# Count bursts of 48, 48 and 32 rows with four count banks, and fewer filler products at the start

## The edit

Tiles 0 and 1 keep their bursts of 32 rows in steps of 11, 11 and 10. From tile 2 on a tile is counted in three bursts of 48, 48 and 32 rows, in steps of 12 rows (the last one 8), and the blocks in which VectorE writes the one-hot rows are cut to match (48, 48, 32 instead of 64, 32, 32). The bursts of the loop stand behind 14, 25 and 34 first-layer products instead of 19, 26, 30 and 34; the transpose is behind the first and the second layer ahead of the second burst, as before. A fourth PSUM bank holds counts. It comes from `fin`: the last 113 classes of the second layer are now written into the free half of the tile's bank of `acc`, so the output addition is made in two parts, and the first layer that uses this bank again waits for it. Ahead of tile 0's last burst stand five fillers instead of eight. ScalarE converts weight chunk 4 ahead of its bits of tile 0's last two bursts instead of behind them. In the last tile the transpose of the tile before stands behind 20 products instead of 26.

```diff
--- before.py
+++ after.py
@@ -19,12 +19,13 @@
 
 
 
-COUNT_SLOTS = 3
-STEPS = [(burst + lo, burst + hi) for burst in range(0, TILE, 32) for lo, hi in ((0, 11), (11, 22), (22, 32))]
-COUNT_STEPS = len(STEPS)
-BURSTS = COUNT_STEPS // COUNT_SLOTS
+
+COUNT_SLOTS = 4
+EARLY_BURSTS = [[(burst + lo, burst + hi) for lo, hi in ((0, 11), (11, 22), (22, 32))] for burst in range(0, TILE, 32)]
+BURSTS = [[(lo, min(lo + 12, TILE)) for lo in range(burst, min(burst + 48, TILE), 12)] for burst in range(0, TILE, 48)]
 FIRST_BLOCKS = [(0, 32), (32, 64), (64, 96), (96, 118), (118, 128)]
-BLOCKS = [(0, 64), (64, 96), (96, 128)]
+SECOND_BLOCKS = [(0, 64), (64, 96), (96, 128)]
+BLOCKS = [(0, 48), (48, 96), (96, 128)]
 
 
 
@@ -36,16 +37,31 @@
 LEFT_TILES = range(1, TILES - 1)
 
 
-HI_BEFORE = [19, 26, 30, 34]
+HI_BEFORE = [14, 25, 34]
 WARM_UP = 14
-KEEP_WARM = 8
-
-assert len(HI_BEFORE) == BURSTS and TILES % 2 == 0
-assert LEFT == 8 and CHUNK_HI * CHUNKS == HI and 11 * HI <= BANK
+
+KEEP_WARM = [8, 8, 5]
+
+assert len(HI_BEFORE) == len(BURSTS) and TILES % 2 == 0
+assert LEFT == 8 and CHUNK_HI * CHUNKS == HI and 12 * HI <= BANK
 
 
 def blocks_of(t):
-    return FIRST_BLOCKS if t == 0 else BLOCKS
+    return (FIRST_BLOCKS, SECOND_BLOCKS)[t] if t < 2 else BLOCKS
+
+
+def bursts_of(t):
+    return EARLY_BURSTS if t < 2 else BURSTS
+
+
+def steps_of(t):
+    return [step for burst in bursts_of(t) for step in burst]
+
+
+def steps_until(t, row=TILE - 1):
+
+    earlier = sum(len(steps_of(u)) for u in range(t))
+    return earlier + 1 + [lo <= row < hi for lo, hi in steps_of(t)].index(True)
 
 
 def blocks_until(t, row):
@@ -102,7 +118,12 @@
         wrap_psum = digit_bank[0:IDS, TILE:2 * TILE]
         id_psum = digit_bank[0:IDS, 2 * TILE:3 * TILE].bitcast(i32)
         acc = ctx.enter_context(nc.psum_tensor("acc", [TILE, 2 * BANK], f32))
-        fin = ctx.enter_context(nc.psum_tensor("fin", [P, 2 * BANK], f32))
+        fin = ctx.enter_context(nc.psum_tensor("fin", [P, BANK], f32))
+
+        def products_psum(t, part):
+
+            lo, hi = BANKS_OF_CLASSES[part]
+            return fin[:, lo:hi] if part == 0 else acc[:, t % 2 * BANK + D:t % 2 * BANK + D + hi - lo]
 
         hT_psum = [acc[:, half * BANK:half * BANK + D].rearrange("p (c b) -> p c b", c=D_HALVES)
                    for half in range(2)]
@@ -172,7 +193,7 @@
 
             def turn_left_bits(t):
 
-                sp.wait_ge(bits_ready, (t + 1) * COUNT_STEPS)
+                sp.wait_ge(bits_ready, steps_until(t))
                 sp.dma_start(left_dram[:, :], bits[0:LEFT, t % 2, HI - 1, :].bitcast(f32)).then_inc(left_stored, 16)
                 n = LEFT_TILES.index(t)
                 sp.wait_ge(left_stored, 16 * (n + 1))
@@ -281,7 +302,7 @@
                     if n == 0:
                         dve.wait_ge(digits_ready, t)
 
-                    dve.wait_ge(counted, (t - 1) * COUNT_STEPS + hi // 32 * COUNT_SLOTS)
+                    dve.wait_ge(counted, steps_until(t - 1, hi - 1))
                 rows = slice(t * TILE + lo, t * TILE + hi)
                 for digits, at, width in ((lows, 0, LO), (highs, LO, HI)):
                     if t == 0 and n == 0 and digits is highs:
@@ -308,8 +329,9 @@
                 dve.wait_ge(fin_ready, t + 1)
                 if t >= 2:
                     dve.wait_ge(y_stored[t % 2], (t // 2) * 16)
-                nc.vector.tensor_tensor(y[:, t % 2, :], fin[:, 0:CLASSES], b2_s[:, :], ALU.add)\
-                    .then_inc(y_ready, 1)
+                for part, (lo, hi) in enumerate(BANKS_OF_CLASSES):
+                    last = nc.vector.tensor_tensor(y[:, t % 2, lo:hi], products_psum(t, part), b2_s[:, lo:hi], ALU.add)
+                last.then_inc(y_ready, 1)
 
             dve.wait_ge(const_made, 1)
             nc.vector.tensor_copy(digit_bank[:, 0:LO // 2].bitcast(i32), digit[:, :].bitcast(i32))\
@@ -368,16 +390,15 @@
                 nc.scalar.activation(w_parts[:, chunk(c), 0, :], w1_s[:, chunk(c), :], ACT.Copy)\
                     .then_inc(w_high_ready, 1)
 
-            def to_bits(t, step):
-                lo, hi = STEPS[step]
-                act.wait_ge(counted, t * COUNT_STEPS + step + 1)
-                if step == 0 and t >= 2:
+            def to_bits(t, lo, hi):
+                act.wait_ge(counted, steps_until(t, lo))
+                if lo == 0 and t >= 2:
                     act.wait_ge(acc_ready, t - 1)
                     if t - 2 in LEFT_TILES:
                         act.wait_ge(left_landed[t % 2], 16 * (LEFT_TILES.index(t - 2) // 2 + 1))
                 nc.scalar.activation(
                     bits[:, t % 2, :, lo:hi],
-                    counts[:, step % COUNT_SLOTS, 0:(hi - lo) * HI].rearrange("p (b k) -> p k b", k=HI),
+                    counts[:, (steps_until(t, lo) - 1) % COUNT_SLOTS, 0:(hi - lo) * HI].rearrange("p (b k) -> p k b", k=HI),
                     ACT.Sign).then_inc(bits_ready, 1)
 
             def take_high(t):
@@ -397,8 +418,8 @@
                 last.then_inc(hT_ready, 1)
 
             def burst_to_bits(t, burst):
-                for step in range(burst * COUNT_SLOTS, (burst + 1) * COUNT_SLOTS):
-                    to_bits(t, step)
+                for lo, hi in bursts_of(t)[burst]:
+                    to_bits(t, lo, hi)
 
             def load_left(n):
 
@@ -415,9 +436,9 @@
             split_high(2)
             burst_to_bits(0, 1)
             split_high(3)
+            split_high(4)
             burst_to_bits(0, 2)
             burst_to_bits(0, 3)
-            split_high(4)
             for c in range(5, CHUNKS - 1):
                 split_high(c)
             burst_to_bits(1, 0)
@@ -433,7 +454,7 @@
             act.wait_ge(small_landed, 3 * 16)
             for t in range(TILES):
                 take_high(t)
-                for burst in range(BURSTS):
+                for burst in range(len(BURSTS)):
                     if t + 2 < TILES:
                         burst_to_bits(t + 2, burst)
                     if burst == 0:
@@ -448,14 +469,14 @@
         def _(pe):
             def count(t, burst):
                 made = 0
-                for step in range(burst * COUNT_SLOTS, (burst + 1) * COUNT_SLOTS):
-                    if blocks_until(t, STEPS[step][1] - 1) > made:
-                        made = blocks_until(t, STEPS[step][1] - 1)
+                for lo, hi in bursts_of(t)[burst]:
+                    if blocks_until(t, hi - 1) > made:
+                        made = blocks_until(t, hi - 1)
                         pe.wait_ge(hot_ready, made)
-                    if t * COUNT_STEPS + step >= COUNT_SLOTS:
-
-                        pe.wait_ge(bits_ready, t * COUNT_STEPS + step - COUNT_SLOTS + 1)
-                    lo, hi = STEPS[step]
+                    step = steps_until(t, lo) - 1
+                    if step >= COUNT_SLOTS:
+
+                        pe.wait_ge(bits_ready, step - COUNT_SLOTS + 1)
                     for r in range(lo, hi):
                         last = nc.tensor.matmul(counts[:, step % COUNT_SLOTS, (r - lo) * HI:(r - lo + 1) * HI],
                                                 hot[:, r, 0:LO], hot[:, r, LO:LO + HI], start=True, stop=True)
@@ -468,9 +489,11 @@
             def first_layer(t, lo, hi):
                 half = t % 2
                 if lo == 0:
-                    pe.wait_ge(bits_ready, (t + 1) * COUNT_STEPS)
+                    pe.wait_ge(bits_ready, steps_until(t))
                     if t >= 2:
                         pe.wait_ge(h_ready, t - 1)
+
+                        pe.wait_ge(y_ready, t - 1)
                 end = HI - 1 if t in LEFT_TILES else HI
                 for k in range(lo, min(hi, end)):
                     if t == 1 and k % CHUNK_HI == 0:
@@ -507,7 +530,7 @@
 
             def products(t, part, c):
                 lo, hi = BANKS_OF_CLASSES[part]
-                return nc.tensor.matmul(fin[:, lo:hi], hT[:, t % 2, c, :], w2_s[:, c, lo:hi],
+                return nc.tensor.matmul(products_psum(t, part), hT[:, t % 2, c, :], w2_s[:, c, lo:hi],
                                         start=(c == 0), stop=(c == D_HALVES - 1))
 
             def last_products(n, c):
@@ -526,11 +549,11 @@
 
             pe.wait_ge(const_made, 3)
             keep_warm(WARM_UP)
-            for burst in range(BURSTS):
+            for burst in range(len(EARLY_BURSTS)):
                 count(0, burst)
-                if burst < BURSTS - 1:
-                    keep_warm(KEEP_WARM)
-            pe.wait_ge(bits_ready, COUNT_STEPS)
+                if burst < len(EARLY_BURSTS) - 1:
+                    keep_warm(KEEP_WARM[burst])
+            pe.wait_ge(bits_ready, steps_until(0))
             for c in range(5):
                 first_tile(c)
             count(1, 0)
@@ -556,9 +579,9 @@
                 first_layer(t + 1, done, HI)
 
             t = TILES - 2
-            first_layer(t + 1, 0, HI_BEFORE[1])
+            first_layer(t + 1, 0, HI // 2)
             transpose_h(t)
```

(2 more changed lines are left out.)

## The program it belongs to

```python
B, M, N, D, C = (1024, 100, 5000, 256, 625)
bipr = jnp.zeros((b, n + 1), jnp.float32)
bipr = bipr.at[jnp.arange(b)[:, None], x].set(1.0)
bipr = bipr[:, :-1]
h = bipr @ W1.T + b1
return h @ W2.T + b2
```

## Where the time went without the edit

| | |
|---|---|
| median of 3 runs | 140.08 us (139.87 to 140.44) |
| the profiled execution's own time | 140.0 us |
| its span in the profile | 138.2 us |
| TensorE products (PE) | 132.4 us busy, 96% |
| VectorE (DVE) | 110.0 us, 80% |
| GpSimd (POOL) | 80.0 us, 58% |
| ScalarE (ACT) | 66.9 us, 48% |
| chain that ended last, by engine | PE 95%, ACT 1%, DVE 1%, POOL 1% |
| chain, by work on PE | first layer 47% and 6% and 1%, counts 19%, second layer 11%, fillers 9% |
| mean granted clock of TensorE | 0.997 |

### One profiled run, no edit

One profiled execution on the slowest core, in us unless ns is written; L12 is line 12 of the kernel. 1 busy time (PEld: TensorE's weight loads), 2 busy tenths in 40 slices (PEclk: granted clock), 3 DMA queues, 4 the chain that ended last, 5 costly groups with the idle time before them and its releaser, 6 DMA issues.

```text
span 138.2 us, 3479 instructions
## 1 busy us (share of the span) xinstructions
PE 132.4 (96%) x1502; PEld 107.4 (78%) x1502; DVE 110.0 (80%) x100; ACT 66.9 (48%) x147; POOL 80.0 (58%) x53
## 2 busy tenths in 40 slices
PE   5999889999999999999999999999999999999990
PEld 5999878887867886878868886788687777888770
DVE  2999999999997999699988999699969994010032
ACT  4499698962419514770548151842386054811110
POOL 2699969995049979804991299324980499020000
PEclk9999999999999999999999999999999999999998
DMA  3999994344612010101002100201020100100004
GB/s 85 358 321 299 350 365 145 81 83 82 66 1 97 1 1 5 75 26 1 0 0 97 2 0 5 93 6 1 0 93 6 4 0 31 67 0 5 0 13 172
DMA packets 14811, 10.49 MB, mean 76 GB/s; under 512 B 6996, under 2 KB 13544, under 8 KB 14796
## 3 DMA queue, kind: packets, MB, share of 16 engines
q1 hardware_dynamic: 13564, 9.09, 22.5%
q10 hardware_dynamic: 1232, 1.18, 5.0%
HBM read 7.69 MB, written 2.58 MB: 74 GB/s over the span
## 4 chain that ended last, share of the span: by engine, by line
PE 95%; ACT 1%; DVE 1%; POOL 1%; issue 0%; POOLq 0%
PE acc L478 47%; PE counts L460 19%; PE fin L510 11%; PE fin L466 9%; PE acc L494 6%; PE acc L505 1%; PE acc L489 1%; PE counts L515 1%; ACT bits L378 1%; DVE y L349 1%; POOL ident L203 0%; POOL digit L199 0%; POOL ident L201 0%; POOLq L203 0%; POOLq L199 0%
## 5 line engine op out<-in xcount | busy, mean ns | idle before, releaser
L289 DVE TENSOR_TENSOR hot<-lows,digit_bank 100x4096 bf16<-100x4096 bf16 (+3 forms) x26 | 72.1, 2772 | 5.4 <-ACT highs L355 5.3
L478 PE MATMUL acc<-w_parts,bits 128*128 128x512 f32 x274 | 69.1, 399 | 0.0
L378 ACT ACTIVATE bits<-counts 128x440 fp32r<-128x440 f32 (+1 forms) x96 | 44.7, 546 | 49.6 <-PE counts L460 49.6
L478 PEld LDWEIGHTS acc<-w_parts,bits 128*128 128x128 f32 x274 | 49.1, 188 | 9.7 <-issue 0.2
L460 PEld LDWEIGHTS counts<-hot 100*128 100x128 bf16 x1024 | 29.0, 96 | 5.8 <-issue 5.6
L460 PE MATMUL counts<-hot 100*128 100x40 bf16 x1024 | 31.3, 180 | 0.0
L238 POOL TENSOR_TENSOR left_terms<-w_left,left_bits 128x2048 f32<-128x2048 f32 x6 | 21.6, 3604 | 16.2 <-DMA left_bits<-left_dram 16.2
L245 POOL TENSOR_TENSOR left_terms<-left_terms 128x1024 f32<-128x1024 f32 (+2 forms) x18 | 26.3, 1459 | 1.4
L289 DVE TENSOR_TENSOR hot<-highs,digit_bank 100x1280 bf16<-100x1280 bf16 (+3 forms) x26 | 25.1, 965 | 0.0
L210 POOL TENSOR_TENSOR w_parts<-w_place,w_parts 128x1024 fp32r<-128x1024 f32 x10 | 23.5, 2382 | 1.3 <-ACT w_parts L368 1.3
L510 PE MATMUL fin<-w_s,hT 128*128 128x512 f32 (+1 forms) x56 | 16.4, 432 | 0.0
(11 more groups left out here) (36 smaller groups left out, 34.8 us busy)
## 6 DMA issues: line engine op xcount, KB each, us to landing
w_place<-w SPq DMA_DIRECT2D x10, 512.0 KB, 9.7
out<-y SPq DMA_DIRECT2D x7, 312.5 KB, 2.6
w_left<-w ACTq DMA_DIRECT2D x4, 256.0 KB, 8.6
w_s<-w SPq DMA_DIRECT2D x1, 625.0 KB, 7.7
b_s<-b SPq DMA_DIRECT2D x1, 312.5 KB, 7.6
ids_i<-ids SPq DMA_DIRECT2D x1, 300.0 KB
out<-y ACTq DMA_DIRECT2D x1, 128.0 KB, 2.1
out<-y SPq DMA_DIRECT2D x1, 128.0 KB, 2.2
```

The costliest lines, as they stand in the source:

```text
L289: last = nc.vector.tensor_tensor(hot[:, lo:hi, at:at + width].rearrange("m b (v w) -> m b v w", w=2), digits[:, rows, :].unsqueeze(2).broa ...
L378: nc.scalar.activation(bits[:, t % 2, :, lo:hi], counts[:, step % COUNT_SLOTS, 0:(hi - lo) * HI].rearrange("p (b k) -> p k b", k=HI), ACT. ...
L478: last = nc.tensor.matmul(acc[:, half * BANK:(half + 1) * BANK], bits[:, half, k, :], w_parts[:, k].rearrange("p x d -> p (x d)"), start=( ...
```

## Expected

TensorE was taken to set the time, with the chain of waits on it for 95% of the span. The sum was 140.08 - 0.65 (start) - 0.1 (conversion) - 0.65 (loop) = 138.7 us, range 138.1 to 139.6.

## Measured

Change in run time: -0.49%.

The changed kernel takes 139.35 us (median of 22 runs, 138.89 to 141.57) against 140.16 us (median of 22, 139.87 to 140.44) for the kernel before: a ratio of 0.9951, 95% interval 0.9938 to 0.9964. By the ratio it gains about 0.7 us (0.8 us by the two medians), half of the 1.4 us forecast. Its runs lie further apart than those of the kernel before.

A forecast was written before the change was run, and what follows sets the result against it.

The forecast's parts named there:

- Fillers: Start, tile 0's last burst: five fillers instead of eight let it begin 0.7 us sooner, gaining about 0.65 us.
- One turn less per tile: Tile loop: one burst per tile disappears, saving a turn from counts to products, about 0.11 us; six tiles, 0.65 us.
- The forecast's reserve: Tile loop: the gain is perhaps 0.9 us instead of 0.65 if the turn into a burst costs something too.
- Early conversion of chunk 4: Start: ScalarE's earlier conversion keeps GpSimd's low parts ahead of the first layer, worth 0.1 us at most.
- The way to a slower end that was named: Tile 0's first layer: granted clock falls; half speed costs nearly 5 us, a third of that ends near 141; slower 0.07.
- New waits in the loop: Loop: new waits end early; first block done 1.2 us before its counts, two-part addition adds about 0.1 us within VectorE's slack.

## Afterwards

### Why the forecast gain came out half

The main cause of the measured gain is the start: three fillers fewer let tile 0's last burst and the first layer start earlier, at 17.19 us instead of 17.72. With the loop changed and the start as before, the kernel took 139.52 us; with the three fillers taken out as well and nothing else, 139.03 us. This is 0.49 us by the medians, 0.67 by the ratios to the kernel before and 0.53 in the traces. The gain came out at half of the forecast because two of its steps failed: the loop gave about 0.3 us, not 0.65, which is the larger part, and the early conversion of weight chunk 4, booked as a gain of up to 0.1 us, tied the first layer to a landing that varies and cost about 0.2 us on average by the ratios.

- **Fillers, forecast 0.65 us: mechanism right, size a little high.** The step said that rows 118 to 127, made at 16.12 us, would bound the last bits near 17.0. They did: the counts behind them waited for VectorE, the last bits came at 17.14 us and the first product at 17.19, 0.53 us earlier than before.
- **One turn less per tile, forecast 0.11 us for each of six tiles: mechanism right, size wrong, the larger of the two steps that failed.** The step took a run of products at 0.226 us for each plus a constant 0.11 us for the turn from counts, so that a run less would save all of 0.11. The turn is not constant. A run of 4 takes 1.01 to 1.02 us, which leaves 0.11; in the new loop the run of 9 takes 2.17 us and that of 19 takes 4.43: the slope is still (4.43 - 2.17) / 10 = 0.226, but the turn is 0.136. The run behind the transpose grew from 7 products to 11, and what it takes beyond 0.226 us for each grew from 0.04 to 0.06 us. So about 0.11 us was saved, about half of it was lost in the longer runs, and all first-layer products of a tile went from 9.21 to 9.15 us, 0.06 us; a tile from 14.90 to 14.82. With the loop alone the whole kernel gained 0.24 us by the ratio (0.9983, 0.9960 to 1.0006, by itself not clear of noise) and 0.32 by the medians. The forecast's reserve, that the turn into a burst might cost as well, was empty: counts take 3.27 us per tile in four bursts and in three. The Trainium skill, page "TensorE: Matmul & The Clock Gate", section "Back-to-back issue gap", has small products start no closer than about 25 ns; the trace agrees, 48 counts in 1.22 us are 25.4 ns each, in either size of burst.
- **Early conversion of chunk 4, forecast up to 0.1 us of gain: no gain but a cost, the other step that failed.** It looked at whom the conversion serves and not at what now stands behind it in ScalarE's order. What it looked at was there, and small: GpSimd lost its idle 1.30 us, and the last four products ahead of the loop with the loop's first fourteen take 4.42 us, against 4.45 with the conversion late again. What it left out is the landing. Chunk 4 landed between 13.08 and 14.04 us in the seven profiled executions with the old order of loads. In one of them it landed at 13.28 us, and from there conversion, bits and first product followed without a gap, so a landing after about 13.3 us delays the first layer. Undoing the conversion's move gave a ratio of 0.9935, and letting the chunk land earlier (11.59 us) with the move kept gave 0.9932 (0.9919 to 0.9945); in both, the runs drew together from 1.5 us to 0.5 and 0.4. With chunk 5 moved ahead as well, the landing stood in the chain of waits and the median rose to 141.70 us. These three kernels together show that the landing is what costs. How much it costs the changed kernel is an estimate: the intervals of 0.9951 and 0.9932 still overlap a little, and by the medians, each against its own kernel before, the difference is at most 0.05 us. The slow executions carry it, and none of those was profiled for the changed kernel.
- **The way to a slower end that was named, a falling clock at the first layer: not in the usual execution, but real.** The step feared that fewer fillers and a split wait inside the last burst would lower the granted clock at tile 0's first layer. With five fillers it held, and the 20 products took 4.85 us. With chunk 5 ahead of the bits TensorE idled for 1.43 and 1.15 us, the granted clock fell, and the 20 products took 6.46 us. The one run of the changed kernel at 141.57 us has the same mean clock (0.988); that it came about in the same way was not seen in a trace.
- **New waits in the loop: right that none reaches TensorE in the profiled execution.** The addition in two parts took 0.06 us more (57.13 to 57.99 us against 0.80 us), and the first block of one-hot rows was done 1.1 us before its counts. One margin was missed: the second block of tile 3, behind an addition that waits for GpSimd, was done 0.15 us before its counts with chunk 4 converted late again, and 0.05 us before them with chunk 4 landing earlier. Taking that wait away for tile 1's addition did not speed the kernel up (ratio 0.9959), so it is not the main loss. The kernel with the loop alone had three runs of twelve over 140.5 us, with the conversion late; what made these was not found, and whether this margin did was not tried.

### What to carry to other kernels

An instruction moved ahead in an engine's order makes everything behind it wait for whatever it waits for, as ScalarE's bits did here: before moving a conversion up, compare the landing of its load, over several executions, with the start of the next thing on the path, and if the margin is small move the load up with it. A spread that grows with a change can be a sign of such a wait, even where the one profiled execution shows none. A cost fitted as "a constant per turn" from short and long runs should be checked at the lengths that the change will make; and where a burst is cut in fewer pieces, only the turn is saved, less what the longer runs pay for theirs.

### What the hardware showed that was not expected

The turn from counts back to large products is not one number: 0.11 us ahead of runs of 4, 0.136 us ahead of runs of 9 and 19. By the starts of single products in the trace, the first two behind a burst stand 0.31 us apart, the next seven 0.225 to 0.236, and the rest 0.226 to 0.227, so a run of 4 ends before the slow stretch does. Why the products behind a turn stay slow for a while was not tried.

The landing of a weight chunk depended on a small load ahead of it more than by its size. The 300 KB of ids ahead of chunk 4 take under 1 us at the rate of the loads (351 GB/s from 13.0 to 17.2 us), but with them behind chunk 5 it landed, in the one execution profiled, at 11.59 us instead of 13.08 to 14.04. In the trace of the changed kernel the sixteen updates of chunk 4's semaphore come from 11.23 to 13.14 us, those of chunk 3 from 9.03 to 9.99; with the ids moved behind, chunk 4's come from 10.42 to 11.59. The Trainium skill, page "DMA: Bandwidth & Descriptors", section "Why a DMA increments its semaphore by 16 and not by 1", says that a transfer of 100 partitions runs on ten of the sixteen DMA engines; the trace agrees so far that the semaphore of the ids shows eleven updates (ten, and by the same section one for the other six engines at once) and a chunk's sixteen. The engines that carry the ids would then finish chunk 4 later than the others; no run here shows which engine carried what.
